# Two loop helpers of a five-stage MetaFormer kernel, written out as straight code

## The diff under test

Both `Fori` loops become Python loops, so that each engine's program holds every step once, with constant wait values and addresses. Steps, order, buffers and semaphores stay as they are.

```diff
@@ pairs_of (attention)
             for u in range(-4, HALF):
                 emit(Step(eng, u, u, 0, 0, True, False))
-            with eng.Fori(1, STRIPS // 2 - 1) as i:
+            for i in range(1, STRIPS // 2 - 1):
                 for u in range(HALF):
                     emit(Step(eng, u, i * HALF + u, i * 2, i, False, False))
@@ trips (the other four stages)
     for t in range(-ahead, peel * span):
         emit(Trip(eng, sems, count, span, t // span, t % span))
-    with eng.Fori(peel, count // span - 1) as i:
+    for i in range(peel, count // span - 1):
         for u in range(span):
             emit(Trip(eng, sems, count, span, i, u))
```

## The computation

```python
x = x + window_attention(ln_c(x))     # 8x8 shifted windows, 8 heads of 16, cosine q/k, relative bias, mask
t = t + routed_ffn(ln_t(t))           # the 2047 best-scored tokens of each per image
x = x + conv3x3(quantize(ln_c(x)))    # 2-bit weights and activations, 128 -> 128 channels
t = t + graph_experts(ln_t(t))
# graph_experts:
h = (x_flat @ W_gat).reshape(M, HEADS, NUM_EXPERTS)
e = leaky_relu(a_src[src] + a_dst[dst]); alpha = segment_softmax(e, dst)   # 524288 edges + self loops
agg = segment_sum(h[src] * alpha[:, :, None], dst)
scores = layernorm(agg + b_gat).mean(over heads)
w = softmax(top2(scores))
out = sum over 4 experts of gate * (gelu(x @ W1[e] + b1[e]) @ W2[e] + b2[e])
```

## The kernel as it stood

| what | value |
|---|---|
| measured time, median of 3 | 10940.03 us (10927.17 to 10954.37) |
| profiled execution | 10950.05 us, span 10948.2 us |
| busy: PE, DVE, ACT, POOL | 4602.7, 5565.9, 3954.9, 6207.5 us |
| mean granted clock of TensorE | 0.728 |
| DMA | 662.48 MB, of which 4.23 and 1.54 MB on the instruction queues |

### Its profile

How to read it: one execution, slowest core, us unless ns; L and a number is a source line. 1 busy time by engine, 2 the same in 40 slices (tenths; PEclk the granted TensorE clock), 3 DMA queues, 4 the chain that set the end, 5 groups by cost and what they waited for, 6 DMA issues and landing times. The chain is left out here.

```text
span 10948.2 us, 130025 instructions
## 1 busy us (share of the span) xinstructions
PE 4602.7 (42%) x31813; PEld 2736.9 (25%) x31813; DVE 5565.9 (51%) x14498; ACT 3954.9 (36%) x9657; POOL 6207.5 (57%) x6259
## 2 busy tenths in 40 slices
PE   0011777777775998874232222322323323223000
PEld 0011555555553544551111111111101101101000
DVE  9987999999996776551211211212212112112477
ACT  0011877777782554332121211212212212112255
POOL 0000545444451222666777777777777777777675
PEclk9755999999897999876666666666666666666555
DMA  0000111111112222553222222222222222222366
GB/s 21 0 0 36 38 34 37 37 38 37 37 34 85 62 61 75 145 136 60 45 49 44 45 48 44 47 45 46 47 44 47 48 41 49 47 41 49 137 239 242
DMA packets 1325947, 662.48 MB, mean 61 GB/s; under 512 B 1058256, under 2 KB 1239101, under 8 KB 1320765
## 3 DMA queue, kind: packets, MB, share of 16 engines
q1 hardware_dynamic: 1142396, 576.49, 19.3%
q0 software_dynamic: 183104, 80.22, 6.2%
HBM read 344.86 MB, written 313.71 MB: 60 GB/s over the span
## 5 line engine op out<-in xcount | busy, mean ns | idle before, releaser
L1838 POOL DMA_INDIRECT gr_rec<-rec,gr_idx x4096 | 3960.0, 967 | 1248.8 <-issue 1247.9
L1859 PE MATMUL gr_p_h<-gr_tT,gr_w 128*128 128x512 f32 x1568 | 847.2, 695 | 3678.2 <-ACT gr_hT L1893 3646.2
L1978 DVE TENSOR_SCALAR gr_pen<-gr_same 128x64 f32<-128x64 f32 x64 | 13.5, 211 | 3168.1 <-DMA gr_rec<-rec,gr_idx 3168.1
L546 POOL TENSOR_TENSOR at_sq<-at_qk 128x256 f32<-128x256 f32 x392 | 294.2, 750 | 1972.9 <-ACT at_qk L595 1972.3
L1859 PEld LDWEIGHTS gr_p_h<-gr_tT,gr_w 128*128 128x128 f32 x1568 | 347.8, 227 | 4159.1 <-ACT gr_hT L1893 3731.3
L1906 ACT ACTIVATE gr_ee<-gr_dd 128x512 f32<-128x512 f32 x64 | 40.3, 629 | 3595.9 <-DVE gr_dd L1997 3595.9
L1864 PE MATMUL gr_p_y<-gr_hT,gr_w 128*128 128x512 f32 x1568 | 688.9, 592 | 0.0
L1958 DVE STREAM_TRANSPOSE gr_z<-gr_yb 128x2048 f32<-128x2048 f32 x98 | 226.5, 2311 | 893.9 <-ACT gr_yb L1898 863.2
L1893 ACT ACTIVATE gr_hT<-gr_p_h,gr_b 128x512 f32<-128x512 f32 x784 | 517.7, 688 | 189.4 <-PE gr_p_h L1859 186.1
L2146 POOL DMA_INDIRECT cb_a<-scan,cb_idx x392 | 503.0, 1283 | 133.6 <-issue 121.0
L1342 POOL DMA_INDIRECT adst<-co_rec,co_idx x448 | 422.9, 944 | 218.9 <-issue 146.6
(11 more groups left out here) (364 smaller groups left out, 13064.6 us busy)
## 6 DMA issues: line engine op xcount, KB each, us to landing
y<-gr_z SPq DMA_DIRECT2D x392, 256.0 KB, 5.2
cb_y<-y SPq DMA_DIRECT2D x28, 3584.0 KB, 13.1
gr_rec<-rec,gr_idx POOLq DMA_INDIRECT x4096, 2.4
scan<-gr_out SPq DMA_DIRECT2D x64, 768.0 KB
at_xs<-in_x_win SPq DMA_DIRECT2D x56, 448.0 KB, 3.8
x<-at_x SPq DMA_DIRECT2D x56, 448.0 KB, 4.4
ff_x<-x SPq DMA_DIRECT2D x56, 448.0 KB, 3.3
x<-ff_x SPq DMA_DIRECT2D x784, 32.0 KB
```

The costliest lines, as they stand in the source:

```text
L546: nc.gpsimd.tensor_tensor(sq[r][:, :], qk[r][:, :], qk[r][:, :], ALU.mult).then_inc(S["sq"], 1)
L1838: nc.gpsimd.indirect_dma_start(out=rec[s][:, j, :], out_offset=None, in_=rec_dram, in_offset=bass.IndirectOffsetOnAxis(ap=idx[s][:, j:j + ...
L1859: nc.tensor.matmul(p_h[m % 4][:, :], w1[:, P * m:P * (m + 1)], tT[b.k][:, :], start=True, stop=True).then_inc(S["hp"], 1)
```

## A guess before measuring

VectorE was taken to bound attention, with a hole per loop turn. Savings of 84 (attention), 28 (convolution) and 10 us (token network and combination) made 122, giving 10818 us; it said 10825 us, range 10760 to 10880 us.

## Measured

Run time went down by 1.0%.

The kernel took 10829.76 us (median of 4, 10822.91 to 10835.97), against 10942.22 us before (median of 4, 10927.17 to 10954.37): a ratio of 0.9898, 95% interval 0.9881 to 0.9915, or 112 us less. The forecast was 10825 us. The profiled execution took 10822.91 us, with a span of 10821.1 us and a mean granted clock of 0.732.

The account below looks back on a forecast made before the run.

Parts of the forecast that it names:

- The way to the other side: Graph stage: code fetches queue behind gathers' packets, 3 us hole for each of 64 chunks (192 us), about 11010 us; slower 0.06.

## Review

### Why the prediction was right, and what in it was off

The main cause. In attention each of the two engines TensorE and VectorE had a loop body longer than the code that it keeps at hand. At each of the 25 jumps back to the head of the body the code there had to be fetched: VectorE's sequencer did nothing for 2.9 us from the branch to its next instruction, and TensorE's for 3.8 us (medians). Straight code has no such jump. Attention fell from 2208.2 to 2107.3 us, 100.9 of the 127.1 us between the two profiled executions; with attention alone written out and all other loops kept, the kernel took 0.9914 of its former time, against 0.9898 with everything written out.

That it is the fetch was seen and tested from three sides. In each of VectorE's 25 stops, one packet of 16,384 bytes began on one code queue and one of 8,192 bytes on the other; with VectorE's program alone written out, the second was absent during TensorE's stop (at the other five of 25 jumps one began only as the stop ended). With 26 short jumps back over two instructions added on every engine to the straight attention, the stage took 2102.5 us: the jump is free when its target is at hand. With a body of 28 pairs in place of 14, ScalarE, which had passed its jumps in 0.2 us, began to stall for 2.5 to 2.8 us at each, while VectorE passed the middle of the doubled body, with the same register work and no jump, in 0.2 us. The bytes on the code queues agree: 4.23 + 1.54 = 5.77 MB before, 3.33 + 1.56 = 4.89 MB with attention written out, so the loop had fetched more than the straight code did. The Trainium skill says the same in "Runtime: NRT & Kernel Launch", section "Instruction fetch mechanics": a taken branch whose target lies outside the current window of two pages forces a fetch of the target before execution goes on. This case agrees, at 2.9 us for such a jump on VectorE. How much code each engine keeps was not measured here.

Point by point:

1. The forecast read a hole of 3.2 us in VectorE's timeline every 14 pairs as the jump back, and put 84 us on the path (26 turns of 3.25 us; 26 turns have 25 jumps back). Right in kind, 17 us too small: the stage gave 100.9 us, 4.0 us per jump. VectorE's holes (81.6 us in all) are not the whole price. TensorE stood longer, 3.8 us at a jump, which is 94 us for 25. It then ran 3.4 to 6.3 of the next 8 us at half the clock; over the stage its granted clock rose from 0.91 to 0.95 and its busy time fell from 1630 to 1588 us. VectorE's busy time fell too, from 2010 to 1975 us for the same instructions. Against that, VectorE's waits for ScalarE's tile `at_rs` rose from 2.4 to 21.9 us in 1500 us of the stage. How the last 17 us divide between these was not isolated.

2. It said that nothing else holds VectorE there. That was wrong in a way that the whole change hides. With VectorE alone written out, its holes were gone and 90.0 us of waits for a tile of ScalarE stood in their place, behind TensorE's own stop; the stage gained 30 us of 101. The stops of the two engines lay side by side in time, so the hole had to go from both. What TensorE alone written out would give was not run.

3. It counted 25 to 30 us for the convolution, from 16 holes in TensorE's weight loads, 36.0 us together, which it took for jumps. This was the step that failed. The convolution took 605.3 us before and 610.3 us after, within what chance between executions can give: with loops it took 600.8 to 616.7 us in six kernels. The holes were no jumps: every engine, TensorE too, passed every jump of this stage in 0.4 us or less, and the 16 holes stood 7.4 to 10.9 us behind TensorE's jumps. Each ended 0.14 us after VectorE had written the tile `co_t`, which the load reads. So they were waits for data to which the profile had put no name, and straight code could not remove them: on that line TensorE waited 36.0 us without a name and 29.4 us for `co_t` before, and 87.2 us for `co_t` after.

4. It counted 10 us for token network and combination together. They gave 18.7 us in the two traces, by a gain of 22.4 and a loss of 3.7. The token network is bound by TensorE (busy 835 of 844 us), so that 26 us of idle time of VectorE, which straight code removed, were off the path; without loops it took 847 us in both kernels, against at most 844 us with them. In the combination the loop has five turns, and every engine that works there passed its jumps in 0.4 us or less, so its gain isn't a matter of such stalls. Neither of these two small differences was traced further. With these four stages alone written out the kernel took 0.9991 of its time (0.9982 to 1.0001).

5. It said that the graph stage, half of the span, gains nothing. Right: its 4096 gathers on GpSimd follow each other with the same gap of 0.3 us and a mean of 965 ns after 967, and the stage took 5198.3 us after 5207.0. The 9 us less were not isolated; the other kernel with this stage written out took 5210.7 us.

6. The way to the other side was that straight code would stall on its own fetch. It did not: the code queues carried 7.12 MB for 5.77 MB, no hole above 1.5 us is left among VectorE's waits in the steady part of attention, and the graph stage took no longer than before.

So the total, 122 us forecast as a sum and 112 us measured, owes something to luck. In the two traces, 127 us apart, attention gave 17 us more than forecast, the combination with the token network 9 more and the graph stage 9 that were not forecast, and the convolution gave nothing where 28 us stood in the sum.

### What to carry to other kernels

Look at the branch in the sequencer's records, not at the number of turns: here a loop cost 3 to 4 us a turn on an engine whose next instruction came that long after the branch, and nothing on one where it came after 0.3 us. A hole that the profile puts down to nothing is not yet a jump: see whether it stands at the branch, and whether a tile that the instruction reads was finished just before it. In attention the holes stood at the branch; in the convolution they stood 7.4 to 10.9 us behind it and ended 0.14 us after VectorE's tile. Before shortening or writing out a loop for one engine, list all engines that stall at the same jump, since removing one of two stalls side by side gave 30 us of 101.

### What the runs showed of the hardware that was not expected

- A taken branch cost 0.1 to 0.4 us on an engine that had the target, and 2.7 to 3.2 us (VectorE), 2.5 to 2.8 us (ScalarE) or 3.4 to 4.3 us (TensorE) where it had to be fetched. On VectorE and ScalarE the record of the branch has 40 to 68 ns in either case and the stop lies behind it; on TensorE the record itself is as long as the stop, 3.7 us for 0.2.
- Of the 3.8 us of a TensorE stop, the packet of 16,384 bytes on q8 took about 1.1 us; it began 1.0 us after the branch and ended 1.5 us before the next instruction (medians of 25).
- The stall costs TensorE twice: after about 4 us of standing it ran 3.4 to 6.3 of the next 8 us at a granted clock of 0.50, in a stage whose mean was above 0.9.
- Two kernels with the same engine instructions in attention (some 6155 on VectorE) differed by 35 us in VectorE's busy time, 2010 and 1975 us. The mean of L711 fell from 719 to 699 ns, that of L757 from 314 to 293. The cause was not tested.
